# A DLRM forward pass on one core: another split of the tables between gather and matmul, other stage shares, and ScalarE's copies in another order

## The chip, the core and the metric

The kernel runs on one core of a Trainium2 chip. Its engines are TensorE (PE in the rows, its weight loads PEld), VectorE (DVE), ScalarE (ACT), GpSimd (POOL) and the sync engine's DMA queue (SP). The metric is the device time of one execution in microseconds. Before the change it is 1698.12 us, the median of three runs (1697.12 to 1698.19).

## The reference

2048 samples go through a small network. Cut to what matters:

```python
x = dense_x                                   # 2048 x 13
for W, b in bot:                              # 13 -> 512 -> 256 -> 64
    x = relu(x @ W.T + b)
E = vmap(lambda tab, ix: tab[ix].sum(axis=1), ...)(emb_tables, sparse_idx)   # 26 tables, 4 rows each, 12500 x 64
Tcat = concatenate([x[:, None, :], E], axis=1)          # 27 vectors of 64 for each sample
Z = einsum('bim,bjm->bij', Tcat, Tcat)                  # their products
R = concatenate([x, Z[:, li, lj]], axis=1)              # lower triangle: 351 values
for W, b in top:                              # 415 -> 512 -> 256 -> 1
    h = relu(h @ W.T + b)                     # sigmoid at the last
```

## The kernel before, in words

The samples are cut into 16 groups of 128. For each group the sum of four table rows is needed for each of the 26 tables, and the kernel gets it in two ways.

**Fetched tables.** GpSimd issues one indirect DMA for each table and lookup (L344). Two tables make a pair: eight indirect DMAs into one of eight slots of `fetched` (FETCH_RING). VectorE adds up a pair in one instruction (L535, `sum_lookups`), which counts the semaphore `summed` up. Pairs are numbered from 0 here. Ahead of pair n GpSimd waits until `summed` is at least n - 7 (L340). The four instructions of a table's lookups have no other wait.

**Kept tables.** Up to six tables are not fetched. TensorE makes a 0/1/.. count matrix out of masks (`count_block`, L671), VectorE and ScalarE each copy half of it out of PSUM (`copy_counts`, L527 and L364), and TensorE multiplies it with the table (`multiply`, L689). The smallest piece is a unit: one count block of four matmuls and a quarter of a half table, 12 or 13 matmuls. `SPANS` says how groups are bundled and how many tables each bundle keeps: `(3, 4)` is three groups with four kept tables and so 11 fetched pairs each, `(3, 6)` three groups with six kept tables and 10 fetched pairs each. A kept table costs eight units for each group of its span. The units of a span are worked off beside the groups of the span before it.

**The order.** It begins with a head: 96 units of the first span, in which the tables are also split into three bfloat16 pieces (`split_parts`), eight units for each of 12 half tables. Then come the bottom network of group 0 and the 16 groups, each in 12 stages:

- stages 0 and 1: TensorE transposes the sums of the first 16 and the last ten tables (`transposes`, L741), and both other engines place them (L417, L580)
- stages 2 to 5: TensorE makes the products of 32 samples (`gram`, L758), ScalarE copies them in 16 pieces (`copy_z`, L430)
- stages 6, 7, 8: the top network (L766 and L773, L781, L788) with a relu or the sigmoid on ScalarE after each
- stages 9, 10, 11: the bottom network of the next group (L793, L803, L810), relus on ScalarE

`SHARES` spreads the units of the next span over the stages. All engines run through the same list of stages in their own program order. VectorE places its sums at the start of a stage: `landed_at_stage` is a list of how many pairs are summed by then, made by a small plan at build time (L127 to L137). It keeps a clock `at` out of US_HEAD, US_PAIR, US_SPLIT, US_STEP and US_DENSE, takes a pair as landed US_MARGIN after its time, adds at most `SUMS_AT[stage]` sums in a stage, and never fewer than the group needs. In the head the same constants place the sums (L641). The last span (groups 14 and 15) has no units beside it; there VectorE takes half of the z copies.

Of the kernel before, what the change touches and what calls it, by code (L numbers as in the profile page):

```python
# [16 lines left out]
CHUNKS = 98  # L17
HALF = CHUNKS // 2
EIGHT = 8
SPANS = ((2, 6), (3, 4), (3, 6), (3, 4), (3, 6), (2, 6))  # L20
MASK_RING = 8
AHEAD = 5
FETCH_RING = 8
# [1 line left out]
PIECES = 3  # L25
PART = 7
RAW_RING = 4
SHARES = (3, 3, 9, 9, 9, 9, 2, 2, 2, 2, 2, 2)
SUMS_AT = (1, 0, 1, 1, 1, 1, 5, 1, 0, 1, 1, 0)
STAGES = len(SHARES)  # L30
ACT_SAMPLES, DVE_SAMPLES = (0, 1, 2, 3), ()
US_HEAD, US_PAIR, US_SPLIT, US_STEP, US_DENSE, US_MARGIN = 6.0, 10.1, 24.0, 6.4, 30.0, 14.0


def dlrm_kernel(nc, dense, sparse_idx, kept_idx, emb, kept_rows, bw0, bb0, bw1, bb1, bw2, bb2, tw0x, tw0z, tb0, tw1, tb1,
# [14 lines left out]
    _, tables, lookups = sparse_idx.shape  # L50
# [63 lines left out]
    def units_after_stage(g, stage):  # L114
        return units_before[g * STAGES + stage + 1]

    def z_samples(g, samples, other):
        samples = samples if span_of[g] < len(spans) - 1 else samples[:2] or other[:2]
        return [(r, q) for r in samples for q in range(4)]

    def spread(g, stage, work):
        begin, end = units_before[g * STAGES + stage], units_after_stage(g, stage)
        parts = max(1, end - begin)
        for n in range(parts):
            yield range(begin + n, min(begin + n + 1, end)), work[len(work) * n // parts:len(work) * (n + 1) // parts]

    landed_at_stage = []  # L127
    at = US_HEAD + 2 * US_PAIR + US_SPLIT * first_halves
# [13 lines left out]
    with ExitStack() as ctx:  # L142
# [207 lines left out]
        def _(act):  # L350
# [40 lines left out]
            def kept_units(begin, end):  # L391
                for unit in range(begin, end):
                    i, r = divmod(unit, blocks)
                    m, h, g = steps[i]
                    s, u = uses[m]
                    if i + 1 < len(steps):
                        copy_counts(blocks * (i + 1) + r)
                    if r == blocks - 1 and h == 1 and g == spans[s][-1]:
                        act.wait_ge(multiplied, i + 1)
                        if m >= 2:  # L400
                            act.wait_ge(kept_added, m - 1)
                        for n in range(0, len(spans[s]), 2):
                            size = min(2, len(spans[s]) - n)
                            last = act.activation(kept_raw[:, m % 2, n:n + size, :].rearrange("p g d -> p (g d)"),
                                                  kept_ps[:, n // 2, 0:size * PIECES * dim], ACT.Copy)
                        last.then_inc(kept_copied, 1)

            def after_stage(g, stage):
                kept_units(units_before[g * STAGES + stage], units_after_stage(g, stage))

            def place_low(g, n):
                octet = octets[n]
                at = slice(1 + octet[0], 1 + octet[-1] + 1)
                act.wait_ge(turned, 2 * g + n + 1)
                for unit_range, halves in spread(g, n, (0, 1)):
                    for half in halves:
                        last = act.activation(vec[half * dim:(half + 1) * dim, :, at],  # L417
                                              work_ps[0:dim, 0:len(octet), half * dim:(half + 1) * dim].rearrange("p k b -> p b k"),
                                              ACT.Copy)
                    if 1 in halves:  # L420
                        last.then_inc(placed_low, 1)
                    kept_units(unit_range.start, unit_range.stop)

            def copy_z(g, turn):
                for n, (unit_range, copies) in enumerate(spread(g, 2 + turn, z_samples(g, ACT_SAMPLES, DVE_SAMPLES))):
                    kept_units(unit_range.start, unit_range.stop)
                    if n == 0:
                        act.wait_ge(z_done, turns * g + turn + 1)
                    for r, q in copies:
                        last = act.activation(z_to(turn, r, q), z_from(z_bank(g, turn), r, q), ACT.Copy)  # L430
                last.then_inc(z_copied_act, 1)

            def relu_top1(g):
                act.wait_ge(top1_done, g + 1)
                act.activation(th1[:, :, :], work_ps[:, 0:4, :], ACT.Relu).then_inc(top1_relu, 1)  # L435

            def relu_top2(g):
                act.wait_ge(top2_done, g + 1)
                for m in range(kt2):
                    last = act.activation(th2[:, m, :], work_ps[:, 4 + m, :], ACT.Relu, bias=tb1_sb[:, m:m + 1])  # L440
                last.then_inc(top2_relu, 1)

            def relu_bottom1(g):
                act.wait_ge(bot1_done, g + 1)
                act.activation(bh1[:, :, :], work_ps[:, 0:4, :], ACT.Relu).then_inc(bot1_relu, 1)

            def relu_bottom2(g):
                act.wait_ge(bot2_done, g + 1)
                for m in range(kb2):
                    last = act.activation(bh2[:, m, :], work_ps[:, 4 + m, :], ACT.Relu, bias=bb1_sb[:, m:m + 1])  # L450
                last.then_inc(bot2_relu, 1)

            def make_x(g):
                act.wait_ge(bot3_done, g + 1)
                act.activation(x_sb[0:dim, :], work_ps[0:dim, 6, :], ACT.Relu, bias=bb2_sb[:, 0:1])
                for half in range(2):
                    last = act.activation(vec[half * dim:(half + 1) * dim, :, 0],
                                          work_ps[0:dim, 6, half * dim:(half + 1) * dim], ACT.Relu, bias=bb2_sb[:, 0:1])
                last.then_inc(x_ready, 1)

            def finish(g):
                act.wait_ge(top3_done, g + 1)
                if g >= 2:
                    act.wait_ge(stored[g % 2], 16 * (g // 2))
                act.activation(y[0:1, g % 2, :], work_ps[0:1, 7, :], ACT.Sigmoid,
                               bias=tb2_sb[0:1, 0:1]).then_inc(y_ready, 1)
                act.wait_ge(y_ready, g + 1)
                act.dma_start(out[g * P:(g + 1) * P, :].rearrange("n a -> a n"), y[0:1, g % 2, :]).then_inc(stored[g % 2], 16)
# [16 lines left out]
            for g in range(groups):  # L485
                place_low(g, 0)
                place_low(g, 1)
                for turn in range(turns):
                    copy_z(g, turn)
                relu_top1(g)  # L490
                after_stage(g, 6)
                relu_top2(g)
                after_stage(g, 7)
                finish(g)
                after_stage(g, 8)
                if g + 1 < groups:
                    relu_bottom1(g + 1)
                    after_stage(g, 9)
                    relu_bottom2(g + 1)
                    after_stage(g, 10)  # L500
                    make_x(g + 1)
                    after_stage(g, 11)

        @block.vector
        def _(dve):
# [68 lines left out]
            def place_high(g, n):  # L574
                octet = octets[n]
                at = slice(1 + tables // 2 + octet[0], 1 + tables // 2 + octet[-1] + 1)
                dve.wait_ge(turned, 2 * g + n + 1)
                for unit_range, halves in spread(g, n, (0, 1)):
                    for half in halves:
                        last = dve.tensor_copy(vec[half * dim:(half + 1) * dim, :, at],  # L580
                                               work_ps[dim:P, 0:len(octet), half * dim:(half + 1) * dim].rearrange("p k b -> p b k"))
                    if 1 in halves:
                        last.then_inc(placed_high, 1)
                    kept_units(unit_range.start, unit_range.stop)

            def copy_z(g, turn):
                for n, (unit_range, copies) in enumerate(spread(g, 2 + turn, z_samples(g, DVE_SAMPLES, ACT_SAMPLES[::-1]))):
                    kept_units(unit_range.start, unit_range.stop)
                    if n == 0 and copies:
                        dve.wait_ge(z_done, turns * g + turn + 1)  # L590
                    for r, q in copies:
                        last = dve.tensor_copy(z_to(turn, r, q), z_from(z_bank(g, turn), r, q))  # L592
                if copies:
                    last.then_inc(z_copied_dve, 1)

            dve.wait_ge(base_made, 1)
            dve.tensor_copy(table_base[:, :], base_int[:, :, :].rearrange("p t l -> p (t l)")).then_inc(base_made, 1)
# [314 lines left out]
```

## Time and profile before

| | |
|---|---|
| median of three runs | 1698.12 us |
| the profiled execution | 1698.88 us, its span 1696.6 us |
| TensorE, VectorE, ScalarE busy | 82%, 71%, 58% of the span |
| GpSimd busy | 74%, in 1328 indirect DMAs |
| fetched pairs, kept units | 166, 672 |
| granted TensorE clock, mean | 0.954 |

The span is the time from the first to the last instruction; the execution's own time is 2.3 us longer. Busy is the time in which an engine executes, without the issue time between instructions. "issue" as the releaser of an idle time says that the engine waited for nothing that the profile shows.

### The profile page before, as it was taken

To read this page: it belongs to the slowest core of one execution; us is meant where nothing else is said; L and a number is where in the kernel's file an instruction comes from. 1 tells how busy PE (TensorE), PEld (TensorE's weight loads), DVE (VectorE), ACT (ScalarE), POOL (GpSimd) and SP (SyncE) were. 2 spreads that over 40 slices of the span, in tenths; PEclk is the share of its full clock that TensorE was granted. 3 is DMA by queue.
4 is the path that set the end of the run, shared out by engine and by line. 5 is a ranking of instruction groups with operands and counts; after the bars stand their busy time and mean duration, and the time that the engine had idled before them with its cause. 6 is when DMAs were issued, how large, how long until landed. Compare 5 with 4: busy or idle time off the path is not lost.

```text
span 1696.6 us, 35892 instructions
## 1 busy us (share of the span) xinstructions
PE 1399.5 (82%) x14112; PEld 1073.3 (63%) x14112; DVE 1208.4 (71%) x2189; ACT 984.5 (58%) x2078; POOL 1259.9 (74%) x1337
## 2 busy tenths in 40 slices
PE   3777776898999989898887889798988878888865
PEld 1444444677676766677675667577666766666755
DVE  6989988687878678586765576777858766757532
ACT  3556665575756557375654565564746656566533
POOL 7777777777777777777777777777777777777772
PEclk9999999899999999999998999999999999999977
DMA  5666665443434434334332243442424425344210
GB/s 177 205 220 211 212 216 193 145 148 117 142 90 136 141 90 143 108 117 134 92 134 84 84 142 84 141 141 86 141 84 142 142 84 198 123 160 141 85 27 9
DMA packets 67454, 223.44 MB, mean 132 GB/s; under 512 B 26350, under 2 KB 37374, under 8 KB 58957
## 3 DMA queue, kind: packets, MB, share of 16 engines
q1 hardware_dynamic: 22468, 147.93, 23.9%
q0 software_dynamic: 42496, 43.60, 13.0%
q10 hardware_dynamic: 2326, 29.64, 4.2%
q8 instruction: 114, 1.87, 0.4%
q14 instruction: 50, 0.41, 0.1%
HBM read 192.16 MB, written 28.91 MB: 130 GB/s over the span
## 4 chain that ended last, share of the span: by engine, by line
POOL 63%; issue 21%; PE 9%; DVE 3%; DMA 2%; ACT 2%; SPq 0%; POOLq 0%; DVEq 0%
POOL fetched L344 63%; PE kept_ps L689 5%; PE count_ps L671 2%; DVE counts L527 1%; DMA vec<-in_kept_rows 1%; ACT counts L364 1%; DVE sums L535 1%; DVE vec L541 1%; DMA row_ids<-in_sparse_idx 1%; DMA fetched<-in_emb,row_ids 1%; PE work_ps L773 0%; DVE z L592 0%; PE work_ps L758 0%; PE work_ps L699 0%; ACT table L373 0%
## 5 line engine op out<-in xcount | busy, mean ns | idle before, releaser
L344 POOL DMA_INDIRECT fetched<-in_emb,row_ids x1328 | 1258.4, 948 | 405.6 <-issue 403.5
L689 PE MATMUL kept_ps<-table,counts 128*128 128x192 bf16 x8232 | 826.3, 253 | 12.4 <-DVE table L546 6.4
L527 DVE CAST counts<-count_ps 128x784 bf16<-128x784 f32 x672 | 654.0, 973 | 236.4 <-PE count_ps L671 217.7
L364 ACT ACTIVATE counts<-count_ps 128x784 bf16<-128x784 f32 x672 | 552.8, 823 | 363.4 <-PE count_ps L671 334.9
L689 PEld LDWEIGHTS kept_ps<-table,counts 128*128 128x128 bf16 x8232 | 668.4, 100 | 141.1 <-issue 137.7
L671 PE MATMUL count_ps<-code_mask,lo_mask 32*128 32x392 bf16 x2688 | 243.4, 342 | 130.8 <-DVE counts L527 98.7
L535 DVE TENSOR_REDUCE sums<-fetched 128x128 f32<-128x512 f32 x166 | 169.7, 1029 | 155.6 <-DMA fetched<-in_emb,row_ids 155.5
L671 PEld LDWEIGHTS count_ps<-code_mask,lo_mask 32*128 32x128 bf16 x2688 | 82.1, 91 | 257.7 <-issue 226.3
L430 ACT ACTIVATE z<-work_ps 32x56 f32<-32x56 f32 x896 | 229.9, 257 | 14.0
L519 DVE TENSOR_SCALAR code_mask<-ramp,kept_code 128x392 bf16<-128x392 f16 x672 | 227.2, 338 | 0.0
L773 PE MATMUL work_ps<-z,tw0z_sb 128*128 128x128 f32 x896 | 108.5, 284 | 10.2 <-DVE z L592 10.2
L773 PEld LDWEIGHTS work_ps<-z,tw0z_sb 128*128 128x128 f32 x896 | 107.2, 201 | 10.6 <-issue 6.4
L517 DVE TENSOR_SCALAR lo_mask<-ramp,kept_lo 128x128 bf16<-128x128 f16 x336 | 93.0, 277 | 0.0
L758 PE MATMUL work_ps<-vec 64*128 64x112 f32 x896 | 64.3, 283 | 29.5 <-ACT z L430 29.5
L435 ACT ACTIVATE th<-work_ps 128x512 f32<-128x512 f32 x16 | 9.6, 597 | 130.9 <-PE work_ps L773 108.4
L758 PEld LDWEIGHTS work_ps<-vec 64*128 64x128 f32 x896 | 54.4, 187 | 41.2 <-ACT z L430 39.0
L699 PE MATMUL work_ps<-table,identity 128*128 128x448 bf16 x84 | 32.3, 385 | 45.4 <-ACT table L373 34.0
L541 DVE TENSOR_TENSOR vec<-vec,work_ps 128x448 f32<-128x448 f32 x84 | 51.8, 617 | 18.0 <-PE work_ps L699 17.0
L377 ACT ACTIVATE table<-vec 128x448 bf16<-128x448 f32 x84 | 47.7, 568 | 19.5 <-DVE vec L541 19.5
L580 DVE COPY vec<-work_ps 64x512 f32<-64x512 f32 (+1 forms) x64 | 38.0, 594 | 27.7 <-PE work_ps L741 26.1
L546 DVE TENSOR_TENSOR table<-vec,work_ps 128x448 bf16<-128x448 f32 x84 | 51.6, 615 | 6.6 <-PE work_ps L705 6.6
L417 ACT ACTIVATE vec<-work_ps 64x512 f32<-64x512 f32 (+1 forms) x64 | 35.1, 548 | 29.9 <-PE work_ps L741 29.2
(62 smaller groups left out, 565.6 us busy)
## 6 DMA issues: line engine op xcount, KB each, us to landing
table<-split_rows SPq DMA_DIRECT2D x52, 2352.0 KB
split_rows<-table ACTq DMA_DIRECT2D x12, 2352.0 KB
fetched<-in_emb,row_ids POOLq DMA_INDIRECT x1328
vec<-in_kept_rows SPq DMA_DIRECT2D x84, 224.0 KB
tw0z_sb<-in_tw0z SPq DMA_DIRECT2D x1, 1792.0 KB
row_ids<-in_sparse_idx SPq DMA_DIRECT2D x1, 660.0 KB, 8.9
bw_sb<-in_bw ACTq DMA_DIRECT2D x1, 512.0 KB
tw_sb<-in_tw SPq DMA_DIRECT2D x1, 512.0 KB
```

Source lines behind the costliest of these rows:

```text
L344: pool.indirect_dma_start(out=fetched[:, n % FETCH_RING, t, l, :], out_offset=None, in_=emb_rows, in_offset=bass.IndirectOffsetOnAxis(ap=r ...
L364: act.activation(counts_to(v, 0, 2), counts_from(0, 2), ACT.Copy).then_inc(low_copied, 1)
L430: last = act.activation(z_to(turn, r, q), z_from(z_bank(g, turn), r, q), ACT.Copy)
L517: dve.tensor_scalar(lo_mask[:, m % 2, slot, :], ramp[:, 0:P], kept_lo[:, u, at:at + 1], None, ALU.is_equal)
L519: dve.tensor_scalar(code_mask[:, v % MASK_RING, :], ramp[:, :], kept_code[:, h, u, at:at + 1], None, ALU.is_equal).then_inc(masks_made, 1)
L527: dve.tensor_copy(counts_to(v, 2, 4), counts_from(2, 4)).then_inc(high_copied, 1)
L535: dve.tensor_reduce(sums[:, g % SUMS_RING, k, :, :], fetched[:, n % FETCH_RING, :, :, :].rearrange("p t l d -> p t d l"), AX.X, ALU.add).t ...
L541: dve.tensor_tensor(raw[:, b % RAW_RING, :, :], raw[:, b % RAW_RING, :, :], beside(b, 0), ALU.subtract).then_inc(rest_made, 1)
L671: last = pe.matmul(count_ps[:, q, 0:mask_columns], lo_mask[rows, m % 2, slot, :], code_mask[rows, v % MASK_RING, :], start=True, stop=True)
L689: last = pe.matmul(kept_out(at), counts[:, i % 2, c, :], table[:, k % 2, c, :], start=(at % 2 == 0 and h == 0 and c == 0), stop=(h == 1 an ...
L758: last = pe.matmul(z_bank(g, turn)[:, 4 * half + n, :].rearrange("p (b j) -> p b j", b=4)[:, :, 0:columns], four.rearrange("p b i -> p (b ...
L773: last = pe.matmul(work_ps[:, m, :], tw0z_sb[:, c, m * P:(m + 1) * P], z[:, c, :], start=False, stop=(c == column_sets - 1), skip_group_ch ...
```

## The change

Three things change.

The spans are `((2, 6), (3, 6), (3, 4), (3, 6), (3, 6), (2, 4))` instead of `((2, 6), (3, 4), (3, 6), (3, 4), (3, 6), (2, 6))`. Fetched pairs are 165 instead of 166, units 688 instead of 672. Since units stand beside the span before their own, their places move: groups 0 and 1 have 72 units each instead of 48, groups 2 to 4 have 32 instead of 48, groups 5 to 7 48 instead of 32, groups 8 to 10 48 as before, groups 11 to 13 64 in all instead of 96. The shares give group 0 the units 4, 4, 10, 11, 11, 10, 4, 4, 2, 4, 4, 4 over its stages instead of 2, 3, 8, 8, 8, 8, 2, 1, 2, 2, 2, 2.

The constants of the plan change, and with them the list. In the head 24 sums stand instead of 29. By stage, the list for group 0 is 24, 24, 25, 26, 27, 28, 33, 34, 34, 35, 36, 36 (before: 29, 29, 30, 31, 32, 33, 36, 37, 37, 38, 38, 38); for group 1 it is 37, 37, 38, 39, 40, 41, 46, 47, 47, 48, 49, 49 (before: 39, 39, 40, 41, 42, 43, 47, 47, 47, 48, 49, 49); for group 13 it is 141, 143, 143, 143, 143, 144, 145, 145, 145, 146, 146, 146.

ScalarE's z copies go beside all units of a stage but the last. Its relus, the sigmoid and x come behind the count copy of a stage's first unit, where the stage has more than one.

```diff
-SPANS = ((2, 6), (3, 4), (3, 6), (3, 4), (3, 6), (2, 6))
+SPANS = ((2, 6), (3, 6), (3, 4), (3, 6), (3, 6), (2, 4))
...
-SHARES = (3, 3, 9, 9, 9, 9, 2, 2, 2, 2, 2, 2)
+SHARES = (3, 3, 8, 8, 8, 8, 3, 3, 1, 3, 3, 3)
...
-US_HEAD, US_PAIR, US_SPLIT, US_STEP, US_DENSE, US_MARGIN = 6.0, 10.1, 24.0, 6.4, 30.0, 14.0
+US_HEAD, US_PAIR, US_SPLIT, US_STEP, US_DENSE, US_MARGIN = 6.0, 10.1, 21.0, 6.3, 22.0, 25.0
...
-    def spread(g, stage, work):
+    def spread(g, stage, work, spare=0):
         begin, end = units_before[g * STAGES + stage], units_after_stage(g, stage)
-        parts = max(1, end - begin)
+        parts = max(1, end - begin - spare)
         for n in range(parts):
-            yield range(begin + n, min(begin + n + 1, end)), work[len(work) * n // parts:len(work) * (n + 1) // parts]
+            last = end if n == parts - 1 else begin + n + 1
+            yield range(begin + n, min(begin + n + 1, end)), work[len(work) * n // parts:len(work) * (n + 1) // parts], \
+                range(begin + n + 1, last)
...
-            def after_stage(g, stage):
-                kept_units(units_before[g * STAGES + stage], units_after_stage(g, stage))
+            def beside_stage(g, stage, work, of_group):
+                begin, end = units_before[g * STAGES + stage], units_after_stage(g, stage)
+                first = begin + 1 if end - begin > 1 else begin
+                kept_units(begin, first)
+                work(of_group)
+                kept_units(first, end)
...
             def copy_z(g, turn):
-                for n, (unit_range, copies) in enumerate(spread(g, 2 + turn, z_samples(g, ACT_SAMPLES, DVE_SAMPLES))):
+                for n, (unit_range, copies, rest) in enumerate(spread(g, 2 + turn, z_samples(g, ACT_SAMPLES, DVE_SAMPLES), spare=1)):
                     kept_units(unit_range.start, unit_range.stop)
...
                 last.then_inc(z_copied_act, 1)
+                kept_units(rest.start, rest.stop)
...
-                relu_top1(g)
-                after_stage(g, 6)
-                relu_top2(g)
-                after_stage(g, 7)
-                finish(g)
-                after_stage(g, 8)
+                beside_stage(g, 6, relu_top1, g)
+                beside_stage(g, 7, relu_top2, g)
+                beside_stage(g, 8, finish, g)
```

VectorE in the last seven units of the head, before: `counts` is the count copy, the two masks are those of later units, `sums` is the sum of one fetched pair.

```order
L546 TENSOR_TENSOR table<-vec,work_ps 128x7x64 x2
L535 TENSOR_REDUCE sums<-fetched 128x128
L527 CAST counts<-count_ps 128x2x49x8
L517 TENSOR_SCALAR lo_mask<-ramp,kept_lo 128x128
L519 TENSOR_SCALAR code_mask<-ramp,kept_code 128x392
L527 CAST counts<-count_ps 128x2x49x8
L517 TENSOR_SCALAR lo_mask<-ramp,kept_lo 128x128
L519 TENSOR_SCALAR code_mask<-ramp,kept_code 128x392
L527 CAST counts<-count_ps 128x2x49x8
L517 TENSOR_SCALAR lo_mask<-ramp,kept_lo 128x128
L519 TENSOR_SCALAR code_mask<-ramp,kept_code 128x392
L535 TENSOR_REDUCE sums<-fetched 128x128
```

The same place of the changed program:

```order
L547 TENSOR_TENSOR table<-vec,work_ps 128x7x64 x2
L528 CAST counts<-count_ps 128x2x49x8
L518 TENSOR_SCALAR lo_mask<-ramp,kept_lo 128x128
L520 TENSOR_SCALAR code_mask<-ramp,kept_code 128x392
L528 CAST counts<-count_ps 128x2x49x8
L518 TENSOR_SCALAR lo_mask<-ramp,kept_lo 128x128
L520 TENSOR_SCALAR code_mask<-ramp,kept_code 128x392
L528 CAST counts<-count_ps 128x2x49x8
L518 TENSOR_SCALAR lo_mask<-ramp,kept_lo 128x128
L520 TENSOR_SCALAR code_mask<-ramp,kept_code 128x392
L536 TENSOR_REDUCE sums<-fetched 128x128
```

Before, the 27th sum stands right behind the last split and the 28th three units later; now nothing stands behind the split, and the 23rd sum three units later.

VectorE at the start of stage 6 of group 0, before:

```order
L527 CAST counts<-count_ps 128x2x49x8
L519 TENSOR_SCALAR code_mask<-ramp,kept_code 128x392
L535 TENSOR_REDUCE sums<-fetched 128x128 x3
L527 CAST counts<-count_ps 128x2x49x8
L519 TENSOR_SCALAR code_mask<-ramp,kept_code 128x392
```

And now:

```order
L528 CAST counts<-count_ps 128x2x49x8
L518 TENSOR_SCALAR lo_mask<-ramp,kept_lo 128x128
L520 TENSOR_SCALAR code_mask<-ramp,kept_code 128x392
L536 TENSOR_REDUCE sums<-fetched 128x128 x5
L528 CAST counts<-count_ps 128x2x49x8
```

The row held the 34th to the 36th sum; it holds the 29th to the 33rd.

ScalarE from the end of stage 5 of group 0 to its stage 7, before (`z` is the copy of products, `th` a relu of the top network):

```order
L364 ACTIVATE counts<-count_ps 128x2x49x8
L430 ACTIVATE z<-work_ps 32x14x4 x2
L435 ACTIVATE th<-work_ps 128x512
L364 ACTIVATE counts<-count_ps 128x2x49x8 x2
L440 ACTIVATE th<-work_ps,tb_sb 128x128 x2
L364 ACTIVATE counts<-count_ps 128x2x49x8
```

And now:

```order
L436 ACTIVATE z<-work_ps 32x14x4 x2
L366 ACTIVATE counts<-count_ps 128x2x49x8 x2
L442 ACTIVATE th<-work_ps 128x512
L366 ACTIVATE counts<-count_ps 128x2x49x8 x4
L447 ACTIVATE th<-work_ps,tb_sb 128x128 x2
```

The last count copy of stage 5 has no z copies behind it, and the first of stage 6 stands ahead of the relu.

## Rows read from the trace of the kernel before

**Rows 1.** The page, part 1 and the largest group of part 5.
```profile
PE 1399.5 (82%) x14112; PEld 1073.3 (63%) x14112; DVE 1208.4 (71%) x2189; ACT 984.5 (58%) x2078; POOL 1259.9 (74%) x1337
...
L344 POOL DMA_INDIRECT fetched<-in_emb,row_ids x1328 | 1258.4, 948 | 405.6 <-issue 403.5
```

**Rows 2.** POOL in order of time: start, us, engine, line [idle before <-releaser].
```profile
3.44 1.11 POOL L344 DMA_INDIRECT fetched<-in_emb,row_ids  x1 [1.13 <-DVE row_ids L600]
...
325.50 0.94 POOL L344 DMA_INDIRECT fetched<-in_emb,row_ids  x1 [0.30 <-issue]
...
365.47 0.94 POOL L344 DMA_INDIRECT fetched<-in_emb,row_ids  x1 [0.30 <-issue]
...
495.80 0.94 POOL L344 DMA_INDIRECT fetched<-in_emb,row_ids  x1 [0.30 <-issue]
...
1536.60 0.94 POOL L344 DMA_INDIRECT fetched<-in_emb,row_ids  x1 [0.30 <-issue]
...
1665.33 0.94 POOL L344 DMA_INDIRECT fetched<-in_emb,row_ids  x1 [0.30 <-issue]
```

**Rows 3.** POOL's group L344 in the stretches 0:365.4, 0:495.7 and 0:1536.5.
```profile
L344 POOL DMA_INDIRECT fetched<-in_emb,row_ids x288 | 274.2, 952 | 88.6 <-issue 87.2 <-DVE row_ids L600 1.1 <-DVE sums L535 0.3
...
L344 POOL DMA_INDIRECT fetched<-in_emb,row_ids x392 | 372.9, 951 | 120.3 <-issue 118.9 <-DVE row_ids L600 1.1 <-DVE sums L535 0.3
...
L344 POOL DMA_INDIRECT fetched<-in_emb,row_ids x1224 | 1160.1, 948 | 373.9 <-issue 371.8 <-DVE row_ids L600 1.1 <-DVE sums L535 0.9
```

**Rows 4.** DVE's sums in order of time.
```profile
293.39 1.02 DVE L535 TENSOR_REDUCE sums<-fetched 128x128 f32<-128x512 f32 x1 [4.22 <-DMA fetched<-in_emb,row_ids]
...
324.52 1.03 DVE L535 TENSOR_REDUCE sums<-fetched 128x128 f32<-128x512 f32 x1
...
379.02 2.93 DVE L535 TENSOR_REDUCE sums<-fetched 128x128 f32<-128x512 f32 x3
```

**Rows 5.** PE in order of time: head, group 0, start of group 1.
```profile
251.29 0.34 PE L671 MATMUL count_ps<-code_mask,lo_mask 32*128 32x392 bf16 x4
...
295.43 0.52 PE L671 MATMUL count_ps<-code_mask,lo_mask 32*128 32x392 bf16 x4 [4.99 <-DVE counts L527]
...
297.91 0.51 PE L671 MATMUL count_ps<-code_mask,lo_mask 32*128 32x392 bf16 x4
...
300.33 0.34 PE L671 MATMUL count_ps<-code_mask,lo_mask 32*128 32x392 bf16 x4
...
301.85 0.35 PE L671 MATMUL count_ps<-code_mask,lo_mask 32*128 32x392 bf16 x4
...
313.42 1.54 PE L741 MATMUL work_ps<-identity,sums 128*128 128x128 f32 x8 [1.28 <-ACT vec L457]
...
324.14 1.15 PE L758 MATMUL work_ps<-vec 64*128 64x112 f32 x16
...
337.65 1.15 PE L758 MATMUL work_ps<-vec 64*128 64x112 f32 x16 [0.37 <-ACT z L430]
...
379.32 1.16 PE L766 MATMUL work_ps<-corner 65*128 65x128 f32 x8 [0.38 <-ACT z L430]
...
395.81 0.35 PE L671 MATMUL count_ps<-code_mask,lo_mask 32*128 32x392 bf16 x4 [1.00 <-ACT counts L364]
...
409.96 1.04 PE L741 MATMUL work_ps<-identity,sums 128*128 128x128 f32 x8
...
421.52 1.15 PE L758 MATMUL work_ps<-vec 64*128 64x112 f32 x16
```

**Rows 6.** Busy us (x) of PE, PEld, DVE, ACT, POOL, then PEclk: groups 1, 11.
```profile
410.00:506.60 96.60, 88.48 (x971) 69.67 (x970) 77.14 (x138) 62.20 (x130) 73.14 (x78) 1.00 0.40 127
...
1382.70:1460.60 77.90, 65.42 (x713) 52.34 (x711) 53.50 (x96) 49.12 (x113) 58.80 (x63) 1.00 0.46 151
```

**Rows 7.** The end, all engines in order of time.
```profile
1667.93 1.02 DVE L535 TENSOR_REDUCE sums<-fetched 128x128 f32<-128x512 f32 x1 [2.68 <-DMA fetched<-in_emb,row_ids]
...
1694.72 0.36 ACT L465 ACTIVATE corner<-work_ps,tb_sb 1x128 f32<-1x128 f32 x1 [0.69 <-PE work_ps L788]
```

## What the change does to the time

> **What bounds the kernel now.** I read the page first. TensorE is busy for 82% and GpSimd for 74% [rows 1], but the 405.6 us in which GpSimd is not busy are 403.5 us of "issue": it waits for nobody. In order of time its instructions run from 3.44 to 1665.33 us [rows 2], so one step from start to start is (1665.33 - 3.44) / 1327 = 1.252 us, and a fetched pair of eight costs 10.0 us. 166 pairs are 1662 us of a span of 1696.6. The rest is 3.4 us ahead of the first and 30.3 us from 1666.3 to the end, where the last sum at 1667.93 starts the last group's products and top network [rows 7]. The end is set by GpSimd's stream alone, as long as nothing stops it.
>
> A pair could be priced by GpSimd's busy time: 8 x 0.948 = 7.6 us [rows 1]. The Trainium skill (Perfetto Trace Analysis, GPSIMD Engine Instruction) says that GpSimd spans in a profile are not to be trusted and that consecutive starts should be used. The rows agree: with 7.6 us, 166 pairs would end at 1265 us, and they end at 1666. By the one the fewer pair is worth 7.6 us, by the other 10.0.
>
> What can stop it is the ring of eight slots: pair n needs n - 7 sums. Before, this never happens. Ahead of 365.4 us 288 instructions stand [rows 3], so pair 36 starts at 365.47 and needs 29 sums. The 29th was made in the head and the 34th starts at 379.02 [rows 4]; it is due for pair 41, at 365.47 + 50.0 = 415.5. Spare: 35.5 us, the tightest place that I found. So the question is how late the sums become.
>
> **The change, part by part.** *One pair fewer:* -10.0 us. The sample tail stays: group 15 ends with three sums instead of two, each placed as its pair lands.
>
> *The head with 24 sums for 29.* A unit in the head takes 2.50 us (251.29 to 253.79 [rows 5]). Near its end VectorE waits 4.22 us for a pair to land [rows 4] and TensorE 4.99 us for VectorE; the next two units take 2.48 and 2.42 us where the one behind them takes 1.52 [rows 5]. The 24 sums need pairs that landed long before, so this goes: 5.0 + 0.9 + 1.0 = 6.9. Four sums fewer ahead of it are worth about 0.3 each by the difference of head units with and without a sum, 1.1; a sum now in a 1.52 us unit can cost its own 1.0. Sum: 7.0 (between 4 and 11). Group 0 starts at 313.4 - 7.0 = 306.4 instead of 313.42.
>
> *More units in groups 0 and 1.* A unit costs 1.52 us (300.33 to 301.85 [rows 5]). Stages 0 and 1 took 10.7 us with five units (313.42 to 324.14) and have eight: +4.6, 15.3. Stages 2 to 5 took 55.2 us with 32 units (324.14 to 379.32) and have 42: +15.2, +1.1 for a second copy of finished kept sums (four stages of 13.5, 324.14 to 337.65, are 54.0; the 1.1 above that is the one copy in them), less what ScalarE's new order gives: 70.0. Stage 6 of group 0 thus starts at 306.4 + 15.3 + 70.0 = 391.7.
>
> *ScalarE's order.* A gram waits 0.37 to 0.38 us for the last z copy, four times in a group [rows 5]; with one unit free of copies that goes: -1.5 in 70.0 above. In stages 6 to 11 it can give back the 1.00 us behind the sigmoid [rows 5] and some tenths: -1.5. It could also give nothing, or cost a relu's delay behind one count copy; that lies beside three or four units of TensorE. Per group -3, between 0 and -4; it moves no end by itself.
>
> *Sums placed later, and the sum of all.* The 29th sum is the first of five at stage 6. VectorE starts them 0.3 us ahead of TensorE's stage (379.02 against 379.32), so it is done at 391.7 - 0.3 + 1.0 = 392.4. Pair 36 wants it at 365.5: GpSimd stands for 26.9 us. Written as a change of the spare: five sums fewer are 50.0 us, and the stage starts 12.4 us later (391.7 - 379.3); 35.5 - 50.0 - 12.4 = -26.9. The sums before it are the start of this stop: the 25th is in time for pair 32 (325.50 [rows 2]; done at 323), the 26th to 28th stand one z stage of 16 to 18 us apart where GpSimd wants one each 10.0.
> Group 1: stages 6 to 11 took 30.6 us (379.32 to 409.96) with 11 units; 22 units: +16.7 - 1.5 = 45.8, start at 437.5. Stages 0 and 1: 11.6 (to 421.52) + 4.6, then 70.0: stage 6 at 523.7. There the 42nd sum is done at 524.4. It is wanted by pair 49, the 392nd instruction's follower, at 495.80 [rows 2, 3]: 28.6 us late on the old clock. The stop grows from 26.9 to 28.6.
>
> GpSimd never gets this back, since it has no idle time to give. Span: 1696.6 - 10.0 + 28.6 = 1715.2. The execution is 2.3 us longer, 1717.5; the profiled one of before is 0.8 above its median, so the median becomes about 1717.
>
> *Is it late again?* Group 1 ends at 523.7 + 45.8 = 569.5. Groups 2 to 4 have 32 units: 77.9 us as group 11 [rows 6], 3 x 77 = 231. Groups 5 to 10 have 48: 96.6 as group 1 [rows 6] less about one, 6 x 95.5 = 573. Groups 11 to 13 have 11 units fewer than 32, about 1.1 us each in z stages that ScalarE bounds: 65. Group 13 then starts at 1504, and its 146th sum, at stage 9, is done at about 1562; pair 153 wants it at 1536.60 [rows 2, 3]: 25 us late, 4 us inside the stop there already is. For groups 5 to 12 the same working gives at most about 20. That is a second place as tight as the first, after 13 groups whose lengths I know to a per cent, some 10 us.
>
> **The rivals.** *A second stop at the end of group 13.* For it: only 4 us of spare; if groups 5 to 10 keep 96.6 us it is 7 us more, and the sum is 32 us late. Against it: groups 11 to 13 may be shorter than 65. It would add 3 to 12 us: 1720 to 1729.
>
> *No stop, faster.* The mechanism is the head. The plan's own clock starts group 0 at 278 us with the new US_SPLIT of 21, and at 314 with 24, where the trace has 313.4. Were the head really 28.6 us shorter than I have it (group 0 at 278), no sum would be late, and only the pair would count: 1698.1 - 10.0 = 1688. It decides at 288: from there the stop is under 10 us and the change gains. Against it: 96 units at 2.50 us are 240, the first stands behind some 30 us of loading and splitting, and neither the splits nor the units change; only five sums and one wait leave.
>
> *A short stop.* If the stages with ten units ran faster than 1.52 us each, or the sums of stage 6 were reached by VectorE well ahead of TensorE. A stop of 10 to 18 us gives 1698 to 1706. Against it: VectorE's count copy waits for TensorE's count block unit by unit.
>
> *TensorE's work counts in full.* 16 more units at 1.52 are 24.3 us; if the chain lay on TensorE through the program it would be 1698 + 24 = 1722 with no gain from ScalarE's order, and 1680 with 3 us from each of 14 groups. Against it: GpSimd's unbroken stream, and group 1, where TensorE was never held up, takes 96.6 us for 11 pairs' 110.
>
> **How the numbers follow.** The forecast (one stop of 22 to 34 us in groups 0 and 1 that sets the end, 1710 to 1722) 0.6; the second stop on top 0.2; a short stop 0.08, a quarter of it near parity; no stop, or under 8 us, 0.08; TensorE's chain 0.04. 1707 to 1731 holds the forecast, the second stop with two us more, and leaves about 0.2 outside. Faster by over 0.2% (3.4 us, about what a measurement of this kernel can tell from no change): 0.08. Within: 0.02. Slower: 0.9.
>
> **What would show it.** GpSimd's rows get, for the first time, idle time released by VectorE's sums: some 3 to 18 us ahead of each of pairs 33 to 36, one to two at about pair 49, nothing much later; busy plus issue fall by one pair's 10.0. Group 0 starts at 304 to 309 and its stage 6 at 389 to 395. The 4.2 us wait for a landing in the head is gone. Gaps of 0.38 us ahead of grams go in groups 0 and 1. The tail from GpSimd's last instruction is 30 us. I am wrong if GpSimd waits little for sums, or if most of its wait lies past 600 us.

## The result, and the profile after

The changed kernel takes 1718.45 us, the median of four runs (1718.21 to 1722.29). The kernel before takes 1697.68, now the median of four. The ratio is 1.0128, with a 95% interval of 1.011 to 1.0145: slower by 1.3%. About 1717 was predicted.

| | before | after |
|---|---|---|
| median | 1697.68 us | 1718.45 us |
| profiled execution, its span | 1698.88, 1696.6 us | 1718.63, 1716.4 us |
| fetched pairs, kept units | 166, 672 | 165, 688 |
| last indirect DMA starts | 1665.33 us | 1685.48 us |
| GpSimd waits for sums | 0.9 us | 34.9 us |
| granted TensorE clock | 0.954 | 0.941 |

From the page after: GpSimd's share of part 1, and its group in part 5 (the rows that answer to [rows 1]).

```profile
PE 1395.0 (81%) x14372; PEld 1071.3 (62%) x14372; DVE 1231.6 (72%) x2228; ACT 998.3 (58%) x2096; POOL 1251.0 (73%) x1329
...
L346 POOL DMA_INDIRECT fetched<-in_emb,row_ids x1320 | 1249.5, 947 | 434.7 <-issue 398.6
```

The busy time fell by 8.9 us with the eight instructions, the issue time by 4.9, and yet the idle time rose from 405.6 to 434.7. (The two falls are 13.8 us together where the prediction had 10.0. Each wait for a sum holds its own 0.3 us of issue time, and there are eight such waits more than before, so 2.4 us have only changed their name.) What it consists of now stands in the list of waits of after (engine and line, what they waited for: us in all, times, longest):

```profile
POOL fetched L346 <- issue: 398.6, 1308, 0.3
...
POOL fetched L346 <- DVE sums L536: 34.9, 11, 8.9
```

GpSimd in order of time shows where. These are all its waits for a sum above 0.3 us, and its last instruction (start, us, engine, line, [idle before <- releaser]):

```profile
325.21 0.94 POOL L346 DMA_INDIRECT fetched<-in_emb,row_ids  x1 [0.75 <-DVE sums L536]
...
341.32 0.94 POOL L346 DMA_INDIRECT fetched<-in_emb,row_ids  x1 [6.42 <-DVE sums L536]
...
359.90 0.94 POOL L346 DMA_INDIRECT fetched<-in_emb,row_ids  x1 [8.90 <-DVE sums L536]
...
377.68 0.94 POOL L346 DMA_INDIRECT fetched<-in_emb,row_ids  x1 [8.10 <-DVE sums L536]
...
394.97 0.95 POOL L346 DMA_INDIRECT fetched<-in_emb,row_ids  x1 [7.59 <-DVE sums L536]
...
526.62 0.94 POOL L346 DMA_INDIRECT fetched<-in_emb,row_ids  x1 [1.60 <-DVE sums L536]
...
1685.48 0.94 POOL L346 DMA_INDIRECT fetched<-in_emb,row_ids  x1 [0.30 <-issue]
```

They stand ahead of pairs 32 to 36 and 49, counting eight instructions to a pair and pairs from 0. The sums that they wait for, on VectorE:

```profile
323.91 1.03 DVE L536 TENSOR_REDUCE sums<-fetched 128x128 f32<-128x512 f32 x1
...
340.01 1.03 DVE L536 TENSOR_REDUCE sums<-fetched 128x128 f32<-128x512 f32 x1
...
358.59 1.04 DVE L536 TENSOR_REDUCE sums<-fetched 128x128 f32<-128x512 f32 x1
...
376.37 1.03 DVE L536 TENSOR_REDUCE sums<-fetched 128x128 f32<-128x512 f32 x1
...
393.68 4.85 DVE L536 TENSOR_REDUCE sums<-fetched 128x128 f32<-128x512 f32 x5
...
525.32 4.85 DVE L536 TENSOR_REDUCE sums<-fetched 128x128 f32<-128x512 f32 x5
```

Each pair starts within half a microsecond of the end of the sum that frees its slot: 340.01 + 1.03 = 341.04 and 341.32. None of these sums has idle time in brackets, so VectorE was not waiting for the data to land; GpSimd waits until VectorE reaches the sum in its own program.

The account of the span, 1716.4 - 1696.6 = 19.8 us: pair 49 starts at 526.62 instead of 495.80 [rows 2], +30.8. From there to the last instruction GpSimd takes 1158.9 us instead of 1169.5, -10.7, of which 10.0 is the missing pair. The tail behind its last start is 30.9 us instead of 31.3, -0.4. 30.8 - 10.7 - 0.4 = 19.7.

TensorE in order of time, the rows that answer to [rows 5]: bottom network, start of group 0, its stages 2 and 6, start of group 1, its stage 6, and the starts of groups 5, 11 and 13.

```profile
299.24 2.04 PE L795 MATMUL work_ps<-corner 14*128 14x128 f32 x8 [1.64 <-DVE vec L646]
...
308.47 1.10 PE L743 MATMUL work_ps<-identity,sums 128*128 128x128 f32 x8 [1.28 <-ACT vec L464]
...
323.61 1.15 PE L760 MATMUL work_ps<-vec 64*128 64x112 f32 x16
...
393.28 1.08 PE L768 MATMUL work_ps<-corner 65*128 65x128 f32 x8
...
439.23 1.04 PE L743 MATMUL work_ps<-identity,sums 128*128 128x128 f32 x8
...
524.92 1.08 PE L768 MATMUL work_ps<-corner 65*128 65x128 f32 x8
...
788.32 1.04 PE L743 MATMUL work_ps<-identity,sums 128*128 128x128 f32 x8
...
1356.62 1.04 PE L743 MATMUL work_ps<-identity,sums 128*128 128x128 f32 x8
...
1472.55 1.04 PE L743 MATMUL work_ps<-identity,sums 128*128 128x128 f32 x8
```

Where [rows 5] had 0.37 and 0.38 us behind the last z copy, the rows of groups 0 and 1 have no idle time at all.

### The profile page after: what moved, and what is told of

Its sections match the earlier page's. It is cut to its first block, busy times and chain, and to the rows that moved or that the text cites. A ratio compares the mean times of both kernels' runs of the same rounds, so it can differ in the third digit from the quotient of the medians.

```text
span 1716.4 us, 36493 instructions
## 1 busy us (share of the span) xinstructions
PE 1395.0 (81%) x14372; PEld 1071.3 (62%) x14372; DVE 1231.6 (72%) x2228; ACT 998.3 (58%) x2096; POOL 1251.0 (73%) x1329
## 4 chain that ended last, share of the span: by engine, by line
PE 46%; ACT 12%; POOL 12%; issue 7%; DVE 5%; DMA 0%; POOLq 0%; DVEq 0%; ACTq 0%
PE kept_ps L691 24%; POOL fetched L346 12%; PE count_ps L673 8%; ACT counts L366 6%; ACT z L436 6%; PE work_ps L775 5%; PE work_ps L760 3%; DVE counts L528 2%; PE work_ps L805 1%; PE work_ps L783 1%; PE work_ps L743 1%; DVE vec L581 1%; DVE sums L536 1%; PE work_ps L795 1%; PE work_ps L768 1%
## 5 line engine op out<-in xcount | busy, mean ns | idle before, releaser
L346 POOL DMA_INDIRECT fetched<-in_emb,row_ids x1320 | 1249.5, 947 | 434.7 <-issue 398.6
L528 DVE CAST counts<-count_ps 128x784 bf16<-128x784 f32 x688 | 669.8, 974 | 283.4 <-PE count_ps L673 248.6
L366 ACT ACTIVATE counts<-count_ps 128x784 bf16<-128x784 f32 x688 | 566.8, 824 | 445.6 <-PE count_ps L673 430.9
L673 PE MATMUL count_ps<-code_mask,lo_mask 32*128 32x392 bf16 x2752 | 246.4, 338 | 86.5 <-DVE counts L528 37.6
L520 DVE TENSOR_SCALAR code_mask<-ramp,kept_code 128x392 bf16<-128x392 f16 x688 | 234.7, 341 | 0.0
L743 PE MATMUL work_ps<-identity,sums 128*128 128x128 f32 x165 | 26.9, 301 | 128.1 <-DVE sums L536 121.9
L743 PEld LDWEIGHTS work_ps<-identity,sums 128*128 128x128 f32 x165 | 20.3, 155 | 130.7 <-issue 128.8
L701 PE MATMUL work_ps<-table,identity 128*128 128x448 bf16 x84 | 32.3, 385 | 47.1 <-ACT table L375 34.9
L542 DVE TENSOR_TENSOR vec<-vec,work_ps 128x448 f32<-128x448 f32 x84 | 51.8, 617 | 19.7 <-PE work_ps L701 18.5
L379 ACT ACTIVATE table<-vec 128x448 bf16<-128x448 f32 x84 | 47.7, 568 | 19.7 <-DVE vec L542 19.7
```

The lines of the kernel that those rows point to most:

```text
L346: pool.indirect_dma_start(out=fetched[:, n % FETCH_RING, t, l, :], out_offset=None, in_=emb_rows, in_offset=bass.IndirectOffsetOnAxis(ap=r ...
L366: act.activation(counts_to(v, 0, 2), counts_from(0, 2), ACT.Copy).then_inc(low_copied, 1)
L520: dve.tensor_scalar(code_mask[:, v % MASK_RING, :], ramp[:, :], kept_code[:, h, u, at:at + 1], None, ALU.is_equal).then_inc(masks_made, 1)
L528: dve.tensor_copy(counts_to(v, 2, 4), counts_from(2, 4)).then_inc(high_copied, 1)
L673: last = pe.matmul(count_ps[:, q, 0:mask_columns], lo_mask[rows, m % 2, slot, :], code_mask[rows, v % MASK_RING, :], start=True, stop=True)
L743: last = pe.transpose(work_ps[:, k - octets[n][0], :], rows.rearrange("p t d -> p (t d)"), identity[:, :])
```

## The experiments

The theory: GpSimd's stream sets the end, and sums placed too late for a ring of eight stop it. The rivals: the 16 added units on TensorE set the end; the 72 units beside groups 0 and 1 stop GpSimd wherever the sums stand; the five sums taken from the head are the whole cause; ScalarE's order is what counts.

### A longer ring

```diff
-FETCH_RING = 8
+FETCH_RING = 12
```

> The changed kernel with twelve slots in the ring of fetched pairs instead of eight; every instruction stands where it stood. Theory (the sums come too late for a ring of eight): four more slots are 40 us more of spare, more than the 30.8 us by which GpSimd was held, so its stream is unbroken, the rows have no wait of GpSimd for sums over 0.5 us, and the time falls by about 31 us to 1688 (1685 to 1692). Rival (the 16 added units on TensorE set the end): the time stays at 1715 to 1720.

Measured: 1687.54 us, ratio to before 0.9937 (0.9921 to 0.9954). From its page:

```profile
L346 POOL DMA_INDIRECT fetched<-in_emb,row_ids x1320 | 1249.5, 947 | 403.2 <-issue 400.8
```

The idle time is issue again, and the 31 us are gone with every instruction where it stood. The units on TensorE are there as before, so they do not set the end. One pair fewer is worth 10.1 us here, and not the 7.6 of the busy time. The Trainium skill (Perfetto Trace Analysis, Optimization Strategy) says that the same gap repeating on the engine that should be saturated can mean too few buffers for the next tile. The four gaps of 6.4 to 8.9 us ahead of pairs 33 to 36 look like that, and four more buffers removed them; but the run with fitted constants below removes them with eight buffers, so eight are too few only for sums as late as these.

### The constants of before in the changed kernel

```diff
-US_HEAD, US_PAIR, US_SPLIT, US_STEP, US_DENSE, US_MARGIN = 6.0, 10.1, 21.0, 6.3, 22.0, 25.0
+US_HEAD, US_PAIR, US_SPLIT, US_STEP, US_DENSE, US_MARGIN = 6.0, 10.1, 24.0, 6.4, 30.0, 14.0
```

> The changed kernel with the plan's constants of before: 29 sums in the head, every later sum some stages earlier. Theory: no wait of GpSimd for sums in groups 0 and 1, so the pair's 10 us come through, 1688; unless sums that stand ahead of their landings hold up VectorE, and TensorE behind it, so long that they set the end: then the time lies between 1690 and 1720 with an unbroken GpSimd stream that ends at 1655. Rival (the 72 units beside groups 0 and 1 hold GpSimd up wherever the sums stand): GpSimd still waits 20 to 30 us ahead of pairs 33 to 49, time 1710 to 1720.

Measured: 1719.30 us, ratio 1.0123 (1.0106 to 1.014). The time is that of the changed kernel, and the profile is another. (The profiled execution is the longest of the four, 1724.62 us.) In its list of waits:

```profile
POOL fetched L346 <- issue: 400.7, 1315, 0.3
...
DVE sums L536 <- DMA fetched<-in_emb,row_ids: 141.3, 37, 10.1
...
PE count_ps L673 <- DVE counts L528: 130.7, 85, 9.0
```

And in order of time, the longest of these waits on VectorE and what it did to TensorE, then GpSimd's last instruction and the last top network:

```profile
1221.38 1.02 DVE L536 TENSOR_REDUCE sums<-fetched 128x128 f32<-128x512 f32 x1 [10.09 <-DMA fetched<-in_emb,row_ids]
...
1223.43 0.51 PE L673 MATMUL count_ps<-code_mask,lo_mask 32*128 32x392 bf16 x4 [9.02 <-DVE counts L528]
...
1225.91 0.51 PE L673 MATMUL count_ps<-code_mask,lo_mask 32*128 32x392 bf16 x4
...
1653.96 0.94 POOL L346 DMA_INDIRECT fetched<-in_emb,row_ids  x1 [0.30 <-issue]
...
1718.44 0.60 PE L790 MATMUL work_ps<-th,tw_sb 128*1 128x128 f32 x4 [0.72 <-ACT th L447]
```

GpSimd ends at 1655 us, as one pair fewer promises, but the span ends 67 us behind its last start, where the tail behind the last pair needs 31. A sum that stands in VectorE's program ahead of its pair's landing holds up the count copies behind it, and TensorE with them: TensorE waits for count copies for 130.7 us, and for 37.6 in the changed kernel. So placing the sums later is not a mistake as such: with these spans the old places happen to cost as much on one side as the new ones on the other. Both the rival of the units in groups 0 and 1 and the hope of a plain 10 us fall here.

### ScalarE's order alone

The kernel before with the new `spread`, `copy_z` and `beside_stage`, and nothing else.

> The kernel before with ScalarE's new order alone: spans, shares and constants of before. Theory (GpSimd's stream sets the end): no change, 1698 within 2 us, although the gaps of 0.38 us ahead of the grams go. Rival (the order shortens every group by 3 us and that counts): 1660 to 1690.

Measured: 1699.09 us, ratio 1.0008 (0.9998 to 1.0017). No change that can be told. VectorE spends the time gained in waiting for landings: 171.0 us in 50 waits, where it was 155.5 in 41.

```profile
L536 DVE TENSOR_REDUCE sums<-fetched 128x128 f32<-128x512 f32 x166 | 170.5, 1032 | 171.2 <-DMA fetched<-in_emb,row_ids 171.0
```

### The new constants alone

The kernel before with `6.0, 10.1, 21.0, 6.3, 22.0, 25.0`.

> The kernel before with the new constants alone: spans, shares and order of before, 24 sums in the head. Theory (sums placed later are the cause, the units only add to it): the 29th sum stands at stage 6 of group 0, at about 373 to 375, and GpSimd is held some 8 to 10 us ahead of pairs 34 to 36; the later groups have 48 units where the plan's clock runs as fast as before but starts 30 us too early, so more stops follow: 1707 at least, up to 1780. Rival (the units in groups 0 and 1 are the cause): 48 units keep it in time, 1698.

Measured: 1743.27 us, ratio 1.0269 (1.0252 to 1.0286). GpSimd's first three stops and its longest:

```profile
345.86 0.94 POOL L344 DMA_INDIRECT fetched<-in_emb,row_ids  x1 [1.42 <-DVE sums L535]
...
360.33 0.94 POOL L344 DMA_INDIRECT fetched<-in_emb,row_ids  x1 [4.78 <-DVE sums L535]
...
373.85 0.94 POOL L344 DMA_INDIRECT fetched<-in_emb,row_ids  x1 [3.84 <-DVE sums L535]
...
1489.58 0.94 POOL L344 DMA_INDIRECT fetched<-in_emb,row_ids  x1 [15.57 <-DVE sums L535]
```

Pair 36 starts 8.4 us later than at 365.47 [rows 2], as expected, with only 48 units in the group. In all GpSimd waits 49.6 us for sums here. The late places alone are enough for a stop. Most of the step from 8.4 to 29.5 is units: of the 24 that group 0 has more, 13 stand ahead of stage 6, and 13 x 1.52 is 19.8 us. With these constants the lists of later groups stop GpSimd as well, the last time for 15.57 us ahead of pair 144.

### Spans and shares alone

The kernel before with the new `SPANS` and `SHARES`.

> The kernel before with the new spans and shares alone: constants and ScalarE's order of before. Against the run with the old constants in the changed kernel this differs in ScalarE's order only. Theory: there the compute side sets the end (GpSimd's last instruction is at 1655, TensorE's at 1721 us), so here the order counts: without it each group is some 1 to 3 us longer and the time is 1725 to 1750, with GpSimd unbroken. Rival (the order is worth nothing anywhere, as in the kernel before with the order alone): 1719.

Measured: 1727.89 us, ratio 1.017 (1.0153 to 1.0187), GpSimd unbroken, its last instruction at 1655.66. Against 1719.30 with the new order this is 8.6 us (7.7 if each is taken against the kernel before as measured beside it, 1698.47 and 1697.61): ScalarE's order does count once the compute side sets the end. TensorE waits for a z copy ahead of a gram for 45.5 us in 42 places here, and for 6.1 us in 11 with the new order. Most of these 39 us do not reach the end: with the new order TensorE waits 130.7 us for VectorE's count copies, and 91.1 here.

### Constants fitted to the trace

```diff
-US_HEAD, US_PAIR, US_SPLIT, US_STEP, US_DENSE, US_MARGIN = 6.0, 10.1, 21.0, 6.3, 22.0, 25.0
+US_HEAD, US_PAIR, US_SPLIT, US_STEP, US_DENSE, US_MARGIN = 6.0, 10.1, 23.5, 6.1, 24.0, 12.0
```

> The changed kernel with the plan's constants fitted to its own trace: US_SPLIT 23.5 (group 0 then starts at 308 on the plan's clock, where the trace has 308.5), US_STEP 6.1, US_DENSE 24, US_MARGIN 12; ring of eight, all else as in the changed kernel. Theory (sums later than 30 us after landing stop GpSimd, sums ahead of landing stop VectorE; between them both go free): GpSimd unbroken or held under 3 us, time 1687 to 1691. Rival (groups of 72 units cannot be fed from a ring of eight): 1705 to 1720.

Measured: 1687.58 us, ratio 0.9934 (0.9918 to 0.9951). With the ring of eight, one line of numbers is worth 31 us. GpSimd's idle time is all but issue alone:

```profile
L346 POOL DMA_INDIRECT fetched<-in_emb,row_ids x1320 | 1251.1, 948 | 403.1 <-issue 401.4
```

The expectation's limit of 30 us behind the landing is too tight: the 33rd and the 46th sum start some 62 and 63 us behind it here and stop nothing. But they leave only 5.5 us of spare ahead of pair 40 and 4.5 ahead of pair 53. The line changes the plan's clock (the first constants) and its margin (25 to 12) at once, and no run separates the two. An estimate from the plan's lists and this trace, where the first sum of stage 6 of group 1 is done at 530.4: the fitted clock with the margin of 25 would put the 44th sum there, some 16 us late for pair 51, and the margin of 12 with the clock of the changed kernel the 43rd, some 26 us late for pair 50. By this both were needed.

### The head's five sums back

```diff
-                due = max(summed_to, int(((unit + 1) * US_SPLIT / units_per_half + US_SPLIT - US_MARGIN) / US_PAIR))
+                due = max(summed_to, int(((unit + 1) * 24.0 / units_per_half + 24.0 - 14.0) / US_PAIR))
```

> The changed kernel with the head's 29 sums of before and the changed list from group 0 on (so its 25th to 29th sums no longer stand in stages 2 to 6 of group 0). Group 0 starts some 4 us later. Theory (each late place stops GpSimd by itself, and the largest lateness decides): the stop ahead of pair 36 is replaced by one ahead of pair 37, for the 30th sum at stage 6 (some 20 to 24 us), and the 42nd sum at stage 6 of group 1 still fixes the total at 33 to 37 us: 1719 to 1725. Rival (the five sums taken from the head are the whole cause): 1688 to 1695.

Measured: 1724.41 us, ratio 1.0157 (1.014 to 1.0174).

```profile
396.42 0.95 POOL L346 DMA_INDIRECT fetched<-in_emb,row_ids  x1 [21.26 <-DVE sums L536]
...
510.63 0.94 POOL L346 DMA_INDIRECT fetched<-in_emb,row_ids  x1 [4.14 <-DVE sums L536]
...
527.92 0.94 POOL L346 DMA_INDIRECT fetched<-in_emb,row_ids  x1 [7.58 <-DVE sums L536]
```

One stop ahead of pair 37 takes the place of four, and the 41st and 42nd sum make up the rest ahead of pairs 48 and 49. Pair 49 starts at 527.92 instead of 526.62, 32.1 us behind its start before the change, a little under the 33 to 37 expected. The five sums were the first late ones, not the cause; the list of group 1 is late by itself. It is the largest lateness that counts, not the number of late places. The time is 6.0 us longer than that of the changed kernel, though, of which this account gives 1.3; the rest stays open.

### 163 pairs

```diff
-SPANS = ((2, 6), (3, 6), (3, 4), (3, 6), (3, 6), (2, 4))
+SPANS = ((2, 6), (3, 4), (3, 6), (3, 6), (3, 6), (2, 6))
...
-FETCH_RING = 8
+FETCH_RING = 12
...
-US_HEAD, US_PAIR, US_SPLIT, US_STEP, US_DENSE, US_MARGIN = 6.0, 10.1, 21.0, 6.3, 22.0, 25.0
+US_HEAD, US_PAIR, US_SPLIT, US_STEP, US_DENSE, US_MARGIN = 6.0, 10.1, 23.5, 6.1, 24.0, 16.0
```

> The changed kernel with spans ((2, 6), (3, 4), (3, 6), (3, 6), (3, 6), (2, 6)): 163 fetched pairs and 720 units, twelve slots in the ring and constants 6.0, 10.1, 23.5, 6.1, 24.0, 16.0. Theory (as long as GpSimd is never held and the compute side keeps up, each pair fewer is 10.0 us): two pairs fewer than with twelve slots and 165 pairs, 1687.5 - 20 = 1667.5 (1665 to 1671). Rival (the 32 more units use up the 78 us that TensorE waited for the last groups' sums, and the compute side sets the end): 1675 to 1700.

Measured: 1668.18 us, ratio to before 0.9824 (0.9808 to 0.9841). It beats both kernels, by 1.8% and 2.9%. Against 1687.54 two pairs fewer are 19.4 us (20.2 if each is taken against the kernel before as measured beside it). The run changes spans, ring and constants at once, and its trace says that the ring was not needed: the tightest sum has 70.5 us of spare, and with eight slots it would have some 30, by an estimate that takes 40 for four slots. What is left of TensorE's room shows ahead of the last group's two rounds of transposes:

```profile
L346 POOL DMA_INDIRECT fetched<-in_emb,row_ids x1304 | 1234.7, 947 | 398.2 <-issue 395.9
...
1617.87 1.94 PE L743 MATMUL work_ps<-identity,sums 128*128 128x128 f32 x8 [11.70 <-DVE sums L536]
...
1637.99 0.66 PE L743 MATMUL work_ps<-identity,sums 128*128 128x128 f32 x2 [18.18 <-DVE sums L536]
```

The first of these, 11.7 us, is how far the compute side is ahead of GpSimd at the start of the last group in this trace; the second is a wait for the last pairs of the group itself.

## Why the prediction was right, and where it was not

The path, the place and the cause of the stop came out as forecast; one later step missed, and one term was mis-sized.

**GpSimd's stream as the bound, 10.0 us for a pair.** Shown by the longer ring (no stop, 1687.5) and by 163 pairs (two more pairs, 19.4 us).

**Group 0 starts at 306.4.** It started at 308.47; the head's gain of 7.0 us was 4.9. This term was mis-sized, in more than one piece. The units between the last split and the bottom network took 10.6 us (285.5 to 296.1) instead of 16.0 (285.9 to 301.9), 5.4 and so near the 5.9 reckoned for it. But the four sums taken out ahead of them gave 0.4 and not 1.1: in the last two halves of the head TensorE waits 1.54 and 1.78 us for ScalarE's copy of a table piece (L379) where it waited 0.87 both times. Behind the last unit 0.3 was gained, and the bottom network lost 1.1: its first eight matmuls took 2.04 us where they had taken 1.12.

The traces of the experiments show a cause behind this. The head is not of the same length in each execution. With the 29 sums of before, instruction for instruction, group 0 starts at 313.42 in the kernel before, and at 312.48 (old constants), 310.60 (order alone), 309.13 (spans and shares alone) and 310.33 (29 sums back). With 24 sums it starts at 308.47, 308.58 (longer ring) and 306.08 (new constants alone). The 4.22 us wait for a landing, from which most of the 7.0 was reckoned, is one of 4.9 us with the old constants and with the 29 sums back, one of 1.6 us with the order alone, and missing with spans and shares alone. So the kernel before was profiled in the longest head of its kind, and the means of the two kinds are 3.5 us apart.

**More units.** Stages 0 and 1 of group 0 took 15.1 us (15.3 reckoned), stages 2 to 5 69.7 (70.0), group 1 started at 439.2 (437.5), its stage 6 at 524.9 (523.7). The price of 1.52 us for a unit carried over.

**The stop.** Ahead of pair 36 it is 394.97 - 365.47 = 29.5 us where 26.9 was reckoned, ahead of pair 49 30.8 for 28.6. Most of the difference is the head's 2.1 us. The four stops have 6 to 9 us each, within the 3 to 18 named. Pair 32, which the prediction had in time, waits 0.75 us.

**ScalarE's order.** The gaps of 0.38 us went, and alone it moved no end, as reckoned. That it is worth 8.6 us when the compute side sets the end was outside the working.

**A second stop in group 13.** This step missed. The 146th sum was to be done at about 1562, 25 us behind pair 153's old start; it was done at 1527.0, 9.6 us ahead of it. The lengths of the later groups were too long: groups 2 to 4 took 217.6 us together instead of 231, groups 11 and 12 115.9 instead of 130, groups 5 to 10 568.3 instead of 573. I had taken group 11 of before [rows 6] as the model of a light group, where ScalarE bounds the z stages and TensorE waited about a microsecond for each last z copy. Such a stage of five units took 10.7 us there, and takes 9.4 us in the new order. The first row is of the kernel before, whose gram ahead of it starts at 1391.11; the other two are of the changed kernel, group 3:

```profile
1401.81 1.15 PE L758 MATMUL work_ps<-vec 64*128 64x112 f32 x16 [1.19 <-ACT z L430]
...
660.79 1.15 PE L760 MATMUL work_ps<-vec 64*128 64x112 f32 x16
...
670.20 1.15 PE L760 MATMUL work_ps<-vec 64*128 64x112 f32 x16
```

So the order's gain was counted where it is small and left out where it is large, and a rival of 0.2 stood on it. The forecast of 1717 did not need this step, but a smaller first stop would have been wrongly topped up by it.

**The rival with the faster head** had its place right in that everything hung on the head's length, and fell because the plan's US_SPLIT is not the head's speed: group 0 started 30 us behind the plan's 278. With the fitted constants the plan has group 0 at 308.2 and group 1 at 442.0, the trace has 311.5 and 443.4, and the stop is gone.

## What to carry to other kernels

Find the one stream without idle time, and ask of every other engine how far it may run behind before it stops that stream, and how far ahead before it waits for it; here the window was some 67 us wide (seven pairs of 10.0 less 2.6 from a pair's last start to its landing), and with the two sets of constants tried past them, both edges happened to cost about 31 us. Where a static order comes out of a plan with its own clock, hold that clock against the trace and set the margin with it: the plan here was 30 us early at group 0, and refitting clock and margin was worth as much as the longer ring, with only 4.5 us to spare. Only the largest lateness counts, so taking away the first late place may change nothing.

## What the runs showed of the hardware

After a wait of 9.02 us TensorE's next unit took 2.48 us (1223.43 to 1225.91) where one takes 1.52, and in the 5 us from there the granted clock was 0.66 against 1.00 behind it. The mean of 0.66 says that TensorE ran partly at 1.2 and partly at 2.4 GHz in these 5 us. So a wait for a landing is paid a second time, here with about 1 us in the next unit:

```profile
1223.00:1228.00 5.00, 4.57 (x40) 3.12 (x40) 2.92 (x6) 1.65 (x2) 3.78 (x5) 0.66 0.14 27
1228.00:1244.00 16.00, 15.70 (x170) 12.44 (x170) 12.48 (x26) 9.28 (x16) 12.04 (x14) 1.00 0.15 26
```

These rows are of the run with the constants of before: busy time and count of PE, PEld, DVE, ACT and POOL, then PEclk, the DMA share and GB/s. The kernel before shows the same: behind the wait of 4.99 us in its head [rows 5] two units took 2.48 and 2.42 us, and from 295.4 to 300.3 us the granted clock was 0.51, the level of 1.2 GHz.

A short wait does not decide it alone. The bottom network of the changed kernel began behind a wait of 1.64 us, its first eight matmuls took 2.04 us, and the granted clock was 0.66 from 299 to 309 us; in the kernel before it was 0.80 from 305 to 313.4, behind a wait of 1.93. The run with twelve slots has the same instructions up to there and the same wait of 1.64 us, and its eight took 1.12. What made the difference between these two executions is open.
